# Moving the adjacency products and the mask between engines, and extra full matmuls, in a graph attention and expert kernel

## The chip, the cores and the metric

The kernel runs on one core of a Trainium2 chip. The metric is the device time of one execution in microseconds (us). The engines are TensorE (PE in the rows, its weight loads PEld), VectorE (DVE), ScalarE (ACT), GpSimd (POOL) and SyncE (SP), which here only issues DMAs.

## The reference, cut to what matters

There are 16 graphs of 512 nodes with 128 features, 8 heads of 16 and 8 experts, all in float32.

```
q, k, v  = heads(layernorm(x) @ Wq.T), ...
scores   = q @ k.T / 4 + log(adj + 1e-6)
x        = x + softmax(scores) @ v @ Wo.T + bo
p        = softmax(layernorm(x) @ router.T)          # top 2 of 8 experts, renormalised
x        = x + sum over the 2 of gate * w2(silu(w1 x') * w3 x')     # x' = layernorm(x)
```

Since exp(s + log(a + eps)) = exp(s) * (a + eps), the adjacency can enter in two ways: as a mask added to the scores ahead of the exponential, or as a factor multiplied to the weights behind it.

## The kernel before, in words

The first stage projects all graphs to q, k and v. The second, attention with the router, is the one that the change touches. The expert stage and the stage that combines the results follow.

Attention runs in windows, one per graph (`every_window`; windows 4 to 13 are a hardware loop of two windows each). In window b the scores and weights of graph b are made, the row maxima of graph b+1 (`maxima`), the output projection, residual and second norm of graph b-1 (`tail`), the router of graph b-2 (`route`) and the scatter of the rows of graph b-3 (`rows`). Window -1 holds maxima alone. A window has 16 slots. Slots 0 to 7 are the first four heads and 8 to 15 the others; of each eight, slots 0,1 belong to key tile 0, 2,3 to tile 1, 4,5 to tile 2 and 6,7 to tile 3. The layout is transposed: keys on partitions, 512 queries in the free dimension.

Per slot, TensorE computes two score matmuls (L1058) into the banks `ST`, ScalarE takes their exponentials into a slot of the ring `weights` (L796), and the adjacency enters by one of three ways: in a masked slot (0,1,4,8,9,12) TensorE adds the log of the adjacency as two parts (high and low, for float32 accuracy) with four matmuls against four times the identity (L1052) ahead of the scores; in slots 5 and 13 VectorE multiplies the weights with adjacency plus epsilon (L967); in the other eight GpSimd multiplies (L690) with an adjacency to which it had added epsilon once per graph (L714, `adj_ready`). ScalarE makes the log twice (L770 and L773), and VectorE subtracts for the low part (L842).

Also per slot, two matmuls (L1072) make scores of the next graph in the other orientation into `SM`, and VectorE reduces them to row maxima (L960). In every even slot four heads of values (L1018) are summed for the slot pair that lies four slots back. They wait for whichever engine made the product.

The tail shares one PSUM bank, `MISC`: turned maxima (L1027, slots 3 and 11), turned values (L1032, slots 5 and 13), turned attention (L1105, slot 7), output projection (L1111, slot 9), turned normed rows (L1148, slot 15), router (L1087, slot 1), ranks (L1120 to L1129, slot 11). The second norm is a chain: statistics on VectorE (L879, L884), log and exponential on ScalarE (L735, L739, `invert`), the shift -mean*rstd on VectorE (L889, `norm_shift`, at the end of slot 12), and four activations on ScalarE (L756, `norm`, slot 13) before the exponentials of slot 14. GpSimd scatters eight times per window (L700), behind its products of slots as `SCATTER_SLOTS` says.

Each engine runs its program in order, and waits on semaphores. SyncE issues in each window the stacks of the next graph's second heads (L176), the adjacency (L641), then the maxima's rows (L650), and the stacks again for the first heads of the graph after.

Of the kernel before, what the change touches and what calls it, by code (L numbers as in the profile page):

```python
# [22 lines left out]
F32 = mybir.dt.float32  # L23
# [6 lines left out]
P = 128  # L30
# [34 lines left out]
DVE_SLOTS = (5, 13)  # L65
# [52 lines left out]
def place(nc, ctx):  # L118
    m = Memory()

    def sb(name, shape, dt=F32):
        return ctx.enter_context(nc.sbuf_tensor(name, shape, dt))

    def sem(name):
        return ctx.enter_context(nc.semaphore(name))

    m.x = sb("x_all", [P, GRAPHS * TILES, HID])
    m.v = sb("v_all", [P, GRAPHS, TILES * HID])
    m.qs = sb("q_stack", [P, 4, DUO, NODES], F32R)
# [5 lines left out]
    m.mask = sb("log_adj_T", [P, 2, 2, 2, NODES], F32R)  # L135
# [396 lines left out]
def stage_attention(nc, ctx, m, adj_d, qk_d, rows_d, w13_d, w2_d):  # L532
# [20 lines left out]
    whole = sb("log_adj_whole", [P, 2, NODES])  # L553
# [10 lines left out]
    minus_mean = sb("ln2_minus_mean_rstd", [P, TILES])  # L564
# [116 lines left out]
    def gpsimd(pool):  # L681
# [4 lines left out]
        def product(b, u, s):  # L686
            if s == POOL_SLOTS[0]:
                pool.wait_ge(adj_ready, b + 1)
            pool.wait_ge(exp_ready, EXPS * b + 2 * s + 2)
            pool.tensor_tensor(ex[:, s % RING, :, :], ex[:, s % RING, :, :],  # L690
                               adj[:, u, s % HALF // 2, :].unsqueeze(1).to_broadcast([P, 2, NODES]),
                               ALU.mult).then_inc(made_pool, 1)
# [11 lines left out]
        def body(b, n, u, scores, maxima, tail, route, rows):  # L704
            v, nv = 1 - u, n + u
# [14 lines left out]
    def scalar(act):  # L720
# [31 lines left out]
        def norm(c, cn, cu):  # L752
            wait_alone(act, m, scattered[cu], 16 * TILES * TOP * cn)
            wait_alone(act, m, shift_ready, c + 1)
            for t in range(TILES):
                last = act.activation(xn[:, cu, t, 0:HID], m.x[:, c * TILES + t, :], ACT.Identity,  # L756
                                      bias=minus_mean[:, t:t + 1], scale=rstd[:, t:t + 1])
# [7 lines left out]

        def log_mask(b, n, u, k):

            if k == 0:
                wait_alone(act, m, adj_loaded[u], 16 * n + 16)
                act.activation(mask[:, u, 0, :, :], adj[:, u, 0::2, :], ACT.Ln, bias=eps[:, 0:1])  # L770
            if k == 1:
                wait_alone(act, m, mask_ready, b)
                act.activation(whole[:, :, :], adj[:, u, 0::2, :], ACT.Ln, bias=eps[:, 0:1]  # L773
# [9 lines left out]
        def body(b, n, u, scores, maxima, tail, route, rows):  # L783
            for s in range(SLOTS):
# [22 lines left out]
                if s == 3 and scores:  # L807
                    max_high(b, 1)
                if s == 8 and maxima:
# [7 lines left out]
                if s == 13 and tail:  # L817
                    norm(b - 1, n - (1 - u), 1 - u)
# [4 lines left out]
                if s in (11, 12) and tail:  # L823
                    invert(b - 1, s - 11)
# [6 lines left out]
    def vector(dve):  # L831
# [8 lines left out]
        def split_log(b, u):  # L840
            dve.wait_ge(log_whole, b + 1)
            dve.tensor_tensor(mask[:, u, 1, :, :], whole[:, :, :],  # L842
                              mask[:, u, 0, :, :].bitcast(F32), ALU.subtract
# [108 lines left out]
        def body(b, n, u, scores, maxima, tail, route, rows):  # L952
            for s in range(SLOTS):

                for half in (0, 1):
# [7 lines left out]
                    if half == 1 and scores and s in DVE_SLOTS:  # L963
                        if s == DVE_SLOTS[0]:
                            wait_alone(dve, m, adj_loaded[u], 16 * n + 16)
                        wait_alone(dve, m, exp_ready, EXPS * b + 2 * s + 2)
                        dve.scalar_tensor_tensor(  # L967
                            ex[:, s % RING, :, :],
                            adj[:, u, s % HALF // 2, :].unsqueeze(1).to_broadcast([P, 2, NODES]),
                            ADJ_EPS, ex[:, s % RING, :, :], ALU.add, ALU.mult).then_inc(made_dve, 1)  # L970
# [20 lines left out]
                    if tail and s == 12 and half == 0:  # L991
                        norm_shift(b - 1)
# [4 lines left out]
    def tensor(pe):  # L997
        def body(b, n, u, scores, maxima, tail, route, rows):
            v, nv = 1 - u, n + u

            def values(vb, vu, s):
# [9 lines left out]
                elif s in MASK_SLOTS:  # L1011
                    pe.wait_ge(exp_ready, EXPS * vb + 2 * s + 2)
# [23 lines left out]
            for s in range(SLOTS):  # L1036
                if scores:
# [10 lines left out]
                    for h in (0, 1):  # L1048
                        if masked:
                            wait_pos(pe, exp_ready, EXPS * b + 2 * s + h - 1)  # L1050
                            for part in (0, 1):
                                pe.matmul(ST[h], ident4[:, :], mask[:, u, part, kt // 2, :],  # L1052
# [9 lines left out]
                if maxima:  # L1062
# [6 lines left out]
                    wait_pos(pe, max_done, SLOTS * (b + 1) + s - 1)  # L1069
                    for h in (0, 1):  # L1070
# [70 lines left out]
                if s == 15 and tail:  # L1141
# [4 lines left out]
                    pe.wait_ge(xn_ready, b)  # L1146
# [426 lines left out]
```

## Time and profile before

| | us |
|---|---|
| median of 3 runs | 1065.6 (1061.67 to 1068.57) |
| the profiled execution | 1064.56 |
| its span, first to last instruction | 1062.8 |
| TensorE busy in the span | 892.1 |
| VectorE busy | 808.3 |
| GpSimd busy | 680.7 |
| ScalarE busy | 561.7 |

The profile is one execution. Busy times are unions of the instructions' times and say nothing of what waits for what; that is read from the timeline of each engine, where an idle stretch stands in brackets with the engine that ended it. The mean granted clock of TensorE over the span is 0.923 of full.

### The profile page before, as it was taken

The numbers are of one execution on the slowest core, as the hardware profiler recorded it, in microseconds if no ns is written. First come the engines' busy times: TensorE is split into PE (matmuls) and PEld (weight loads), VectorE is DVE, ScalarE is ACT, GpSimd is POOL, SyncE is SP. The second block draws the span as 40 slices with busy tenths as digits, with TensorE's granted clock in tenths as the row PEclk, the third lists the DMA queues.
The fourth block names the chain that finished last, engine by engine and source line by source line (L and its number), as shares of the span: only waits on it lengthen the run. The fifth ranks groups of instructions, "written<-read, shape, count | busy, mean of one in ns | idle before, by whom it ended". The sixth has DMA issues, their size and how long they took to land. (4 is left out here: it accounts for less than half of the span.)

```text
span 1062.8 us, 21786 instructions
## 1 busy us (share of the span) xinstructions
PE 892.1 (84%) x5634; PEld 556.6 (52%) x5634; DVE 808.3 (76%) x1791; ACT 561.7 (53%) x1181; POOL 680.7 (64%) x479
## 2 busy tenths in 40 slices
PE   5866999999989988999899989618999999999800
PEld 3542334444444443444344434218999999999800
DVE  7968768888778778777887783247888988998746
ACT  6541646777666667675767676403333333333334
POOL 4540656687788788877887888652555555555534
PEclk9995879999999999999999999758999999999955
DMA  5985122134223331323132210036777777777367
GB/s 180 331 278 183 64 77 94 52 101 111 86 61 105 90 100 55 113 88 95 60 114 85 71 61 19 25 118 197 217 215 215 223 216 213 218 221 218 124 223 255
DMA packets 76740, 148.13 MB, mean 139 GB/s; under 512 B 17312, under 2 KB 38560, under 8 KB 74656
## 3 DMA queue, kind: packets, MB, share of 16 engines
q1 hardware_dynamic: 68000, 129.73, 40.9%
q0 software_dynamic: 8704, 17.97, 4.8%
q8 instruction: 16, 0.26, 0.1%
q14 instruction: 20, 0.16, 0.1%
HBM read 106.99 MB, written 40.13 MB: 138 GB/s over the span
## 5 line engine op out<-in xcount | busy, mean ns | idle before, releaser
L690 POOL TENSOR_TENSOR weights<-weights,adj_T 128x1024 f32<-128x1024 f32 x128 | 306.2, 2415 | 124.6 <-ACT weights L796 123.3
L796 ACT ACTIVATE weights<-psum 128x512 f32<-128x512 f32 x512 | 277.7, 595 | 185.4 <-PE psum L1058 183.9
L960 DVE TENSOR_REDUCE minus_max<-psum 128x2 f32<-128x1024 f32 x256 | 307.9, 1218 | 78.4 <-PE psum L1072 76.9
L1239 POOL DMA_INDIRECT outs_by_choice<-block_out,row_of_result x144 | 158.7, 1102 | 141.7 <-issue 61.0
L1058 PE MATMUL psum<-q_stack,k_stack 50*128 50x512 f32 x512 | 163.3, 515 | 21.3 <-ACT weights L796 19.7
L1355 PE MATMUL psum<-block_T_parts,w_parts 128*128 128x256 f32 x1296 | 175.8, 290 | 4.1 <-DVE block_T_parts L1266 2.9
L1355 PEld LDWEIGHTS psum<-block_T_parts,w_parts 128*128 128x128 f32 x1296 | 160.7, 192 | 13.4 <-DVE block_T_parts L1266 8.1
L700 POOL DMA_INDIRECT rows_by_expert<-xn,row_index x128 | 136.8, 1069 | 34.5 <-issue 31.6
L1018 PE MATMUL psum<-weights,v_pad 128*32 128x512 f32 x1024 | 141.8, 627 | 16.1 <-POOL weights L690 16.0
L1058 PEld LDWEIGHTS psum<-q_stack,k_stack 50*128 50x128 f32 x512 | 63.3, 189 | 169.6 <-ACT weights L796 114.1
L1072 PE MATMUL psum<-k_stack,q_stack 48*128 48x512 f32 x512 | 130.8, 442 | 11.7 <-DVE minus_max L960 8.8
L1052 PE MATMUL psum<-log_adj_T,four_ident 128*128 128x512 f32 x384 | 124.2, 448 | 6.4 <-ACT weights L796 5.4
L1383 ACT COPY block_T<-psum 128x256 f32<-128x256 f32 x72 | 26.8, 372 | 181.5 <-PE psum L1344 174.8
L1368 PE MATMUL psum<-weights 128*128 128x128 f32 x864 | 108.4, 275 | 0.6 <-DVE weights L1296 0.6
L1368 PEld LDWEIGHTS psum<-weights 128*128 128x128 f32 x864 | 102.1, 192 | 0.8 <-DVE weights L1296 0.7
L1052 PEld LDWEIGHTS psum<-log_adj_T,four_ident 128*128 128x128 f32 x384 | 67.3, 202 | 55.8 <-ACT weights L796 44.5
L1296 DVE TENSOR_TENSOR weights<-weights,psum 128x768 f32<-128x768 f32 x72 | 68.7, 954 | 3.1 <-ACT weights L1391 2.6
L1072 PEld LDWEIGHTS psum<-k_stack,q_stack 48*128 48x128 f32 x512 | 56.8, 199 | 18.8 <-DVE minus_max L960 12.9
L1391 ACT ACTIVATE weights<-psum 128x768 f32<-128x768 f32 x72 | 58.7, 816 | 2.0 <-PE psum L1355 2.0
L1018 PEld LDWEIGHTS psum<-weights,v_pad 128*32 128x32 f32 x1024 | 20.5, 110 | 65.1 <-issue 38.5
L1470 DVE SCALAR_TENSOR_TENSOR results_of_choices<-results_of_choices,gates 128x128 f32<-128x128 f32 x64 | 28.1, 500 | 24.2 <-ACT results_of_choices L1460 24.1
L1344 PE MATMUL psum<-ident,block_rows 128*128 128x128 f32 x144 | 28.0, 277 | 20.1 <-DMA block_rows<-rows_by_expert 20.1
(143 smaller groups left out, 1062.9 us busy)
## 6 DMA issues: line engine op xcount, KB each, us to landing
qk_parts_dram<-weights SPq DMA_DIRECT2D x16, 1024.0 KB, 5.0
adj_T<-adjT SPq DMA_DIRECT2D x16, 1024.0 KB, 5.1
w_block<-w SPq DMA_DIRECT2D x36, 384.0 KB, 3.2
weights<-w SPq DMA_DIRECT2D x72, 192.0 KB, 2.6
weights<-w SPq DMA_DIRECT2D x36, 384.0 KB, 3.4
q_stack<-qk_parts_dram SPq DMA_DIRECT2D x192, 64.0 KB, 2.2
k_stack<-qk_parts_dram SPq DMA_DIRECT2D x192, 64.0 KB, 2.2
block_rows<-rows_by_expert SPq DMA_DIRECT2D x72, 130.0 KB, 3.0
```

Source lines behind the costliest of these rows:

```text
L690: pool.tensor_tensor(ex[:, s % RING, :, :], ex[:, s % RING, :, :], adj[:, u, s % HALF // 2, :].unsqueeze(1).to_broadcast([P, 2, NODES]), A ...
L700: pool.indirect_dma_start(rows_d[:, :], bass.IndirectOffsetOnAxis(ap=pos2[:, cu, t, k:k + 1], axis=0), xn[:, cu, t, :], None).then_inc(sca ...
L796: act.activation(ex[:, s % RING, h, :], ST[h], ACT.Exp, scale=DH ** -0.5).then_inc(exp_ready, 1)
L960: dve.tensor_reduce(mx[:, 2 * (1 - u) + g, col:col + HALF + 1:HALF], SM[s % 2], AX.X, ALU.max, negate=True).then_inc(max_done, 1)
L1018: last = pe.matmul(OT[32 * head:32 * head + 32, :], vp[:, vu, t, g * GROUP + head, :], ex[:, (s + j // 2) % RING, j % 2, :], start=(t == 0 ...
L1052: pe.matmul(ST[h], ident4[:, :], mask[:, u, part, kt // 2, :], start=(part == 0), stop=False)
L1058: pe.matmul(ST[h], ks[row:row + ROWS + SHIFTS, buf, pair, kt * P:(kt + 1) * P], qs[row:row + ROWS + SHIFTS, buf, pair, :], start=not maske ...
L1072: last = pe.matmul(SM[s % 2][:, h, :], qs[row:row + ROWS, buf, pair, qt * P:(qt + 1) * P], ks[row:row + ROWS, buf, pair, :], start=True, s ...
L1239: pool.indirect_dma_start(outs_d[:, :], bass.IndirectOffsetOnAxis(ap=dest[:, q, t:t + 1], axis=0), yr[:, q, t, :], None).then_inc(y_out[q] ...
L1296: dve.tensor_tensor(hid[:, q % 2, :, :], act1[:, q % 2, :, :], H[q % 2][:, :, BLOCK:2 * BLOCK], ALU.mult).then_inc(hid_ready, 1)
L1355: last = pe.matmul(H[q % 2][:, t, a * BLOCK:(a + 1) * BLOCK], w13_parts[:, q % 2, w, c:c + P], xT_parts[:, q % 2, x, :], start=(i == 0), s ...
L1368: last = pe.matmul(Y[:, t2 * P:(t2 + 1) * P], hid[:, (q - 1) % 2, t, t2 * P:(t2 + 1) * P], w2[:, (q - 1) % DEEP, t, :], start=(t == 0), st ...
```

## The change

Slots of key tile 0 (0,1,8,9) go to VectorE, and only those of tile 2 (4,5,12,13) stay masked. So the mask and its log cover one tile instead of two. VectorE's four products are put at its places slot 1 (both halves) and slot 10 (both halves). GpSimd no longer adds epsilon; ScalarE does it, one tile at a time, in slots 9 and 14 of the window before. The norm's shift moves from VectorE to ScalarE: the negated mean as a copy, then four columns scaled by rstd in slot 13; the four norm activations are split over slots 13 and 14. In each odd slot that is not masked (1,3,7,9,11,15) TensorE runs one more matmul, of four times the identity with a full k stack of 128 rows, into the bank `SM` that the maxima matmul overwrites right after; in window -1 it runs two such matmuls in every slot.

```diff
-DVE_SLOTS = (5, 13)
+DVE_SLOTS = (0, 1, 8, 9)
+PRODUCT_AT = {(1, 0): 0, (1, 1): 1, (10, 0): 8, (10, 1): 9}
+MASK_TILE = 2
...
             if s == POOL_SLOTS[0]:
-                pool.wait_ge(adj_ready, b + 1)
+                pool.wait_ge(adj_ready, 2 * b + 2)
...
-                if maxima and s == 5:
-                    wait_alone(pool, m, adj_loaded[v], 16 * nv + 16)
-                    pool.tensor_scalar(adj[:, v, 1::2, :], adj[:, v, 1::2, :], ADJ_EPS, 1.0,
-                                       ALU.add, ALU.mult).then_inc(adj_ready, 1)
...
+                act.activation(minus_mean[:, 0, :], mv[:, :, 0], ACT.Copy, scale=-1.0)
...
+            if k == 2:
+                act.wait_ge(rstd_ready, c + 1)
+                for t in range(TILES):
+                    last = act.activation(minus_mean[:, 1, t:t + 1], minus_mean[:, 0, t:t + 1],
+                                          ACT.Copy, scale=rstd[:, t:t + 1])
+                last.then_inc(shift_ready, 1)
...
-            for t in range(TILES):
+        def norm(c, cn, cu, k):
+            if k == 0:
+                wait_alone(act, m, scattered[cu], 16 * TILES * TOP * cn)
+                wait_alone(act, m, shift_ready, c + 1)
+            for t in (2 * k, 2 * k + 1):
...
+        def add_eps(u, t):
+            act.activation(adj[:, u, t, :], adj[:, u, t, :], ACT.Identity, bias=eps[:, 0:1]
+                           ).then_inc(adj_ready, 1)
...
-                act.activation(mask[:, u, 0, :, :], adj[:, u, 0::2, :], ACT.Ln, bias=eps[:, 0:1])
+                act.activation(mask[:, u, 0, :], adj[:, u, MASK_TILE, :], ACT.Ln, bias=eps[:, 0:1])
...
+                if s in (9, 14) and maxima:
+                    add_eps(1 - u, 1 if s == 9 else 3)
...
                 if s == 13 and tail:
-                    norm(b - 1, n - (1 - u), 1 - u)
+                    invert(b - 1, 2)
+                if s in (13, 14) and tail:
+                    norm(b - 1, n - (1 - u), 1 - u, s - 13)
...
-        def norm_shift(c):
-            dve.wait_ge(rstd_ready, c + 1)
-            dve.scalar_tensor_tensor(minus_mean[:, :], mv[:, :, 0], -1.0, rstd[:, :],
-                                     ALU.mult, ALU.mult).then_inc(shift_ready, 1)
...
-                    if half == 1 and scores and s in DVE_SLOTS:
-                        if s == DVE_SLOTS[0]:
+                    if scores and (s, half) in PRODUCT_AT:
+                        at = PRODUCT_AT[s, half]
+                        if at == DVE_SLOTS[0]:
                             wait_alone(dve, m, adj_loaded[u], 16 * n + 16)
-                        wait_alone(dve, m, exp_ready, EXPS * b + 2 * s + 2)
+                        wait_alone(dve, m, exp_ready, EXPS * b + 2 * at + 2)
...
                     wait_pos(pe, max_done, SLOTS * (b + 1) + s - 1)
+                    if not scores or (s % 2 == 1 and s not in MASK_SLOTS):
+
+                        if s == 0:
+                            pe.wait_ge(four_ready, 1)
+                        for h in (0,) if scores else (0, 1):
+                            pe.matmul(SM[s % 2][:, h, :], ident4[:, :], ks[:, buf, pair, :],
+                                      start=True, stop=True)
```

## Rows read from the trace of the kernel before

**Rows 1.** The page's busy shares, and busy time in the expert stage.

```profile
PE 892.1 (84%) x5634; PEld 556.6 (52%) x5634; DVE 808.3 (76%) x1791; ACT 561.7 (53%) x1181; POOL 680.7 (64%) x479
...
760.00:1000.00 240.00, 238.90 (x1959) 231.40 (x1958) 215.12 (x490) 89.41 (x185) 135.03 (x123) 1.00 0.72 214
```

**Rows 2.** TensorE's timeline: start us, us, work; where windows begin and end.

```profile
99.79 2.07 PE L1052 MATMUL psum<-log_adj_T,four_ident 128*128 128x512 f32 x4
...
134.76 1.18 PE L1052 MATMUL psum<-log_adj_T,four_ident 128*128 128x512 f32 x4 [0.55 <-ACT weights L796]
...
174.37 0.66 PE L1148 MATMUL psum<-ident,xn 128*128 128x128 f32 x4
...
207.90 0.66 PE L1148 MATMUL psum<-ident,xn 128*128 128x128 f32 x4
...
243.01 0.66 PE L1148 MATMUL psum<-ident,xn 128*128 128x128 f32 x4
...
638.86 0.66 PE L1148 MATMUL psum<-ident,xn 128*128 128x128 f32 x4
```

**Rows 3.** TensorE's timeline in window 5: slot 8, and the gaps of slots 10 and 15.

```profile
333.14 1.19 PE L1052 MATMUL psum<-log_adj_T,four_ident 128*128 128x512 f32 x4
334.26 0.50 PE L1058 MATMUL psum<-q_stack,k_stack 50*128 50x512 f32 x2
334.60 0.40 PE L1072 MATMUL psum<-k_stack,q_stack 48*128 48x512 f32 x2
...
340.84 1.06 PE L1018 MATMUL psum<-weights,v_pad 128*32 128x512 f32 x8 [1.30 <-POOL weights L690]
...
350.42 0.98 PE L1058 MATMUL psum<-q_stack,k_stack 50*128 50x512 f32 x2 [1.18 <-ACT weights L796]
```

**Rows 4.** VectorE's timeline, end of a loop window: shift, product, next reductions.

```profile
310.69 0.62 DVE L889 SCALAR_TENSOR_TENSOR ln_minus_mean_rstd<-ln_mean_var,ln_rstd 128x4 f32<-128x4 f32 x1
...
312.71 1.21 DVE L967 SCALAR_TENSOR_TENSOR weights<-adj_T,weights 128x1024 f32<-128x1024 f32 x1
313.84 2.35 DVE L960 TENSOR_REDUCE minus_max<-psum 128x2 f32<-128x1024 f32 x2
```

**Rows 5.** Timelines of VectorE, GpSimd and TensorE around 133 us.

```profile
133.35 3.34 DVE L967 SCALAR_TENSOR_TENSOR weights<-adj_T,weights 128x1024 f32<-128x1024 f32 x1
...
133.24 5.66 POOL L690 TENSOR_TENSOR weights<-weights,adj_T 128x1024 f32<-128x1024 f32 x2 [2.75 <-ACT weights L796]
...
137.97 0.80 PE L1072 MATMUL psum<-k_stack,q_stack 48*128 48x512 f32 x2 [1.61 <-DVE minus_max L960]
```

**Rows 6.** GpSimd's timeline: a scatter beside VectorE's product, epsilon, the products behind it.

```profile
331.54 1.81 POOL L700 DMA_INDIRECT rows_by_expert<-xn,row_index  x1 [0.30 <-issue]
...
334.67 1.33 POOL L714 TENSOR_SCALAR adj_T<-adj_T 128x1024 f32<-128x1024 f32 x1
336.09 4.70 POOL L690 TENSOR_TENSOR weights<-weights,adj_T 128x1024 f32<-128x1024 f32 x2
```

**Rows 7.** ScalarE's timeline: norm, small operations, a copy of 128x512.

```profile
311.54 1.65 ACT L756 ACTIVATE xn<-x_all,ln_minus_mean_rstd,ln_rstd 128x128 f32 x4 [0.76 <-DVE ln_minus_mean_rstd L889]
...
331.87 0.23 ACT L743 COPY top_probs_of_all<-top_probs 128x8 f32 x1
331.95 0.24 ACT L744 CAST xn<-top_experts 128x4 f32<-128x4 uint32 x1
...
335.77 0.62 ACT L762 COPY v_pad<-v_all 128x512 f32 x1
```

**Rows 8.** Busy us (PE, PEld, DVE, ACT, POOL), granted clock, DMA share, GB/s.

```profile
84.00:100.00 16.00, 10.50 (x28) 3.79 (x29) 15.64 (x15) 2.95 (x4) 1.05 (x1) 0.50 0.48 159
100.00:113.00 13.00, 12.40 (x33) 6.36 (x33) 6.36 (x7) 4.79 (x10) 4.10 (x2) 0.50 0.43 136
243.00:639.00 396.00, 363.19 (x2114) 164.07 (x2114) 310.47 (x606) 267.33 (x573) 318.01 (x188) 0.97 0.30 87
315.00:318.50 3.50, 3.50 (x12) 2.14 (x11) 1.19 (x2) 0.52 (x2) 3.50 (x2) 0.51 0.37 100
```

More of the change, by code:

```diff
@@ L134, in place @@
     m.adj_loaded = [sem(f"adj_loaded{u}") for u in (0, 1)]
-    m.mask = sb("log_adj_T", [P, 2, 2, 2, NODES], F32R)
+    m.mask = sb("log_adj_T", [P, 2, 2, NODES], F32R)
     m.vp = sb("v_pad", [P, 2, TILES, HEADS, 32])
@@ L552, in stage_attention @@
     eps = sb("adj_eps", [P, 1])
-    whole = sb("log_adj_whole", [P, 2, NODES])
+    whole = sb("log_adj_whole", [P, NODES])
     osb = sb("values_T", [P, NODES])
@@ L563, in stage_attention @@
     rstd = sb("ln2_rstd", [P, TILES])
-    minus_mean = sb("ln2_minus_mean_rstd", [P, TILES])
+    minus_mean = sb("ln2_minus_mean_rstd", [P, 2, TILES])
     xn = sb("xn2", [P, 2, TILES, WIDE])
@@ L704, in body @@
         def body(b, n, u, scores, maxima, tail, route, rows):
-            v, nv = 1 - u, n + u
             for s in range(SLOTS):
@@ L750, in row_numbers @@
             act.copy(pos2[:, cu, :, :], posf[:, :, :]).then_inc(pos_ready, 1)
-        def norm(c, cn, cu):
-            wait_alone(act, m, scattered[cu], 16 * TILES * TOP * cn)
-            wait_alone(act, m, shift_ready, c + 1)
-            for t in range(TILES):
+        def norm(c, cn, cu, k):
[3 more added lines that the diff above has]
+            for t in (2 * k, 2 * k + 1):
                 last = act.activation(xn[:, cu, t, 0:HID], m.x[:, c * TILES + t, :], ACT.Identity,
-                                      bias=minus_mean[:, t:t + 1], scale=rstd[:, t:t + 1])
+                                      bias=minus_mean[:, 1, t:t + 1], scale=rstd[:, t:t + 1])
             last.then_inc(xn_ready, 1)
@@ L769, in log_mask @@
                 wait_alone(act, m, adj_loaded[u], 16 * n + 16)
-                act.activation(mask[:, u, 0, :, :], adj[:, u, 0::2, :], ACT.Ln, bias=eps[:, 0:1])
+                act.activation(mask[:, u, 0, :], adj[:, u, MASK_TILE, :], ACT.Ln, bias=eps[:, 0:1])
             if k == 1:
                 wait_alone(act, m, mask_ready, b)
-                act.activation(whole[:, :, :], adj[:, u, 0::2, :], ACT.Ln, bias=eps[:, 0:1]
+                act.activation(whole[:, :], adj[:, u, MASK_TILE, :], ACT.Ln, bias=eps[:, 0:1]
                                ).then_inc(log_whole, 1)
@@ L822, in body @@
                     values_copy(b, 0)
-                if s in (11, 12) and tail:
-                    invert(b - 1, s - 11)
+                if s == 11 and tail:
+                    invert(b - 1, 0)
+                if s == 12 and tail:
+                    invert(b - 1, 1)
                 if s == 12 and route:
@@ L841, in split_log @@
             dve.wait_ge(log_whole, b + 1)
-            dve.tensor_tensor(mask[:, u, 1, :, :], whole[:, :, :],
-                              mask[:, u, 0, :, :].bitcast(F32), ALU.subtract
+            dve.tensor_tensor(mask[:, u, 1, :], whole[:, :],
+                              mask[:, u, 0, :].bitcast(F32), ALU.subtract
                               ).then_inc(mask_ready, 1)
@@ L962, in body @@
                                           ALU.max, negate=True).then_inc(max_done, 1)
-                    if half == 1 and scores and s in DVE_SLOTS:
-                        if s == DVE_SLOTS[0]:
+                    if scores and (s, half) in PRODUCT_AT:
+                        at = PRODUCT_AT[s, half]
+                        if at == DVE_SLOTS[0]:
                             wait_alone(dve, m, adj_loaded[u], 16 * n + 16)
-                        wait_alone(dve, m, exp_ready, EXPS * b + 2 * s + 2)
+                        wait_alone(dve, m, exp_ready, EXPS * b + 2 * at + 2)
                         dve.scalar_tensor_tensor(
-                            ex[:, s % RING, :, :],
-                            adj[:, u, s % HALF // 2, :].unsqueeze(1).to_broadcast([P, 2, NODES]),
-                            ADJ_EPS, ex[:, s % RING, :, :], ALU.add, ALU.mult).then_inc(made_dve, 1)
+                            ex[:, at % RING, :, :],
+                            adj[:, u, at % HALF // 2, :].unsqueeze(1).to_broadcast([P, 2, NODES]),
+                            ADJ_EPS, ex[:, at % RING, :, :], ALU.add, ALU.mult).then_inc(made_dve, 1)
                     if route and s == 1:
@@ L990, in body @@
                         normalise(b, 0, half)
-                    if tail and s == 12 and half == 0:
-                        norm_shift(b - 1)
         every_window(body)(dve)
@@ L1010, in values @@
                     pe.wait_ge(exp_ready, EXPS * vb + 2 * (s + 1) + 2)
-                elif s in MASK_SLOTS:
-                    pe.wait_ge(exp_ready, EXPS * vb + 2 * s + 2)
+                elif s in DVE_SLOTS:
                     pe.wait_ge(made_dve, N_DVE * vb + DVE_SLOTS.index(s + 1) + 1)
@@ L1051, in body @@
                             for part in (0, 1):
-                                pe.matmul(ST[h], ident4[:, :], mask[:, u, part, kt // 2, :],
+                                pe.matmul(ST[h], ident4[:, :], mask[:, u, part, :],
                                           start=(part == 0), stop=False)
@@ L1145, in body @@
                         pe.wait_ge(rank_read, b - 1)
-                    pe.wait_ge(xn_ready, b)
+                    pe.wait_ge(xn_ready, 2 * b)
                     for t in range(TILES):
```

## The prediction

> **What bounds the kernel now.** I read the page's shares first, then TensorE's timeline by window, and then the other engines where TensorE stands. On the page TensorE is busiest with 84% of the span. The expert stage (760 to 1000 us) has TensorE 239 of 240 us busy and isn't touched by the change [rows 1]. What remains is the attention loop, from 99.8 us to about 674 us. I call the work of one graph a window and start it at slot 0. Window 0 lasts from 99.79 to 134.76 (35.0 us); window 1 to the turning matmuls at 174.37 (39.6); windows 4 to 14 lie between 243.01 and 638.86, which is 395.85 / 11 = 36.0 us each; window 2 took 33.5 and window 3 35.1 [rows 2].
>
> In a loop window TensorE is almost without a gap. A masked slot pays four matmuls of the mask, 1.12 us from the first of them to the scores (333.14 to 334.26), so 0.28 each; scores and maxima matmuls take 0.34 us a pair. Two gaps stand out: 1.30 us before the values of slot 10, ended by GpSimd, and 1.18 us before the scores of slot 15, ended by ScalarE [rows 3]. Behind such a gap, the same one a window earlier, the clock falls: it is granted at 0.51 of full (the 1.2 GHz level) from 315.0 to 318.5 [rows 8]. The stretch 243 to 639 has a mean of 0.97: 0.03 x 396 = 12 us lost, about 1 us a window. So the bound is TensorE's own order of work, with two waits and a lower clock behind one of them. VectorE (310 of 396 us) and GpSimd (318) have some 20% left [rows 8].
>
> **The change, part by part, for a loop window.**
> *Mask matmuls.* Masked slots go from 0,1,4,8,9,12 to 4,5,12,13: 8 matmuls fewer x 0.28 = -2.3 us on TensorE's path [rows 3].
> *Extra matmuls.* Slots 1,3,7,9,11,15 get one each, full rows and 512 columns like the mask's: 6 x 0.28 = 1.7 us. Those of slots 7 and 15 mostly lie where TensorE would wait for ScalarE's exponentials, so I count +1.2.
> *VectorE.* Four products instead of two. One costs 1.13 us from start to start (312.71 to 313.84) [rows 4], so +2.3. The log's low part halves (1.1 to 0.6: -0.5) and the norm's shift goes (0.55 from 310.69 to the next start) [rows 4]. Sum +1.2 on 28.2 us (310.47 / 11), so VectorE has 29.4 us of work. Where is it late? Products of slots 0 and 1 sit ahead of the reduction of slot 2 and of the router's step that frees the shared bank, which the turning matmul of slot 3 waits for: walking the order of the program from the durations above, TensorE waits 0.4 us there. Products of slots 8 and 9 come behind ten reductions, the residual and the statistics; the values of slot 12 need them: 0.4 us more. Together +0.8 (0 to 2).
> *GpSimd.* The epsilon goes: 1.33 us just ahead of products 6 and 7, which start when it ends [rows 6]. This is the work that the 1.30 us gap waits for. But TensorE also arrives earlier, and the first scatters can slip, so I earn half: -0.6 (0 to -1.3).
> *ScalarE.* Two epsilon additions of 128x512, each like the copy of that size (0.62); against them the two logs of 128x1024 become half as large: even. The negated mean and four shift columns cost what small operations do there, 0.10 from start to start (331.87 to 331.95 for one) [rows 7]: +0.5. Before the exponentials of slot 14 ScalarE stood 0.76 us for VectorE's shift and then ran four norms of 1.65 [rows 7]. Now the shift is its own work and only two norms (0.8) come ahead of slot 14, two behind it. The wait in slot 15 shrinks, but the turning matmuls of slot 15 now wait for the second pair: -0.6 net (0 to -1.2).
> *Clock.* With that gap smaller and a full matmul inside slot 15, I take the falls of these windows as gone: -0.9 of the 1 us (0 to -1.0; a fall in every window would be +0.8, next section).
> *DMA.* SyncE's order is unchanged. The adjacency's load is issued by the same events as before; ScalarE's log comes a little earlier than before in its window, but behind it now stands a masked slot, whose four matmuls hide up to 1 us of lateness: 0.
> *A port.* At 133.24 GpSimd starts a product and at 133.35 VectorE starts one; VectorE's takes 3.34 us instead of 1.21, and GpSimd's next waits in turn (5.66 for two, against 4.70 elsewhere) [rows 4 to 6]. So one of two such operations waits until the other is through. TensorE then stood 1.61 us [rows 5]. Against scatters it is GpSimd that pays: 1.81 us for a pair member with VectorE's product beside it [rows 6]. In the new order products 8 and 9 fall where GpSimd begins 10 and 11 (some 22 us into the window by my walk). If one is caught for a whole GpSimd product, it costs 2.1 us; if scatters stand there, nothing. I take +0.9 (0 to 4).
> The Trainium skill states the same of the two engines' shared ports (SBUF — State Buffer, "SBUF: two separate sides"): a VectorE operation with two SBUF inputs and a GpSimd operation exclude one another, for the whole instruction. By that, the trace agrees (3.34 against 1.21 us).
> Sum: -2.3 + 1.2 + 0.8 - 0.6 - 0.6 - 0.9 + 0.9 = -1.5. I take 34.4 us for a window (36.0 before), 1.6 x 11 = -17.6.
>
> **The other windows,** all with 34.4: window 3 -0.7; window 2 +0.9 (it ran without scatters, without the gap and at full clock, so it has little to give); window 1 -5.2 (its port meeting and the low clock behind it should not recur in that form). Window 15 has no maxima: -1. Before window 0, sixteen slots hold maxima alone, one per 1.13 us at VectorE's pace (15.64 of 16 us busy), and the clock is at 0.50 although TensorE was busy 10.50 of 16 us; it stays there until 113 us [rows 8]. Two full matmuls per slot at 0.28 fit into 1.13 beside 0.34, so this stretch keeps its length, and I expect full clock at the start of window 0. There 12.40 us of TensorE's work ran at half clock [rows 8]; ScalarE's pace holds part of what full clock would give, so -4.5 (0 to -6).
> The Trainium skill (TensorE: Matmul & The Clock Gate, "Why this matters for your kernels") ties the drop to idle gaps between bursts of matmuls. By that, matmuls with gaps as short as these would have kept the clock and the extra ones would bring nothing: the sum would lose the 4.5 us and give 1041, which lies in rival A and takes 0.05 of its chance. The trace differs, with 0.50 at two thirds busy, and I go by the trace.
>
> Total: -17.6 - 0.7 + 0.9 - 5.2 - 1.0 - 4.5 = -28.1. The profiled execution took 1064.56 us, its span 1062.8; the median of the runs is 1065.6, 1 us more, which I neglect. **1064.6 - 28.1 = 1036.5, so 1037 us.**
>
> **Rivals.**
> A. *As above*, 1025 to 1050: chance 0.40.
> B. *The port is never contested and the waits stay hidden.* A window is then TensorE's own work, 33.0 us: -3.0 x 11 = -33, windows 1 to 3 -6.6, -0.5, -2.1, window 0 -5, window 15 -1: 1064.6 - 48 = 1016. For it: in windows 4 to 14 the present products meet only scatters. Against: twice as many products. 0.12.
> C. *Slower: VectorE becomes the bound through the port.* Place: its products 8 and 9 behind GpSimd's 10 and 11. Price: 2.1 us each less 0.4 of slack, +3.8 on 33.5 (my window without port waits) = 37.3, so +1.3 x 11 = 14, windows 2 and 3 +6.0, window 1 -2.3, start -4: 1064.6 + 14 = 1078. It decides from 2.6 us of such waits in a window, which is more than one whole product caught. For it: VectorE's 29.4 us of 33.5 leaves little to catch up with. Against: GpSimd's scatters lie between its product pairs, and a wait of TensorE at slot 10 moves GpSimd later, behind VectorE's. 0.15.
> D. *The clock falls in every window*, since plain slots now stand six in a row: +1.7 (3.5 us at half) on 34.4, so 36.1: 11 x 0.1 = +1, window 3 +1, window 2 +2.6, window 1 -3.5, start -4: 1062. Against: the low stretches of before start behind gaps, never inside an unbroken run of plain slots [rows 3, 8]. 0.18.
> E. *The extra matmuls do not do what they are for*: the stretch before window 0 stays at half clock. A slot then takes 2 x 0.5 + 0.6 = 1.6 us instead of 1.13, 16 x 0.47 = +7.5, and the 4.5 are lost: 1037 + 12 = 1049. 0.10.
> The remaining 0.05 is spread.
>
> **How the numbers follow.** The likeliest is A's 1037. The range 1016 to 1064 holds A, most of E and D, and B down to its own value; C lies outside. A measurement of this kernel tells about 1% (10.7 us) from no change: faster means below 1055. Faster: A 0.40, B 0.12, E 0.10, a part of D 0.05, rest 0.02 = 0.69. Same: the rest of D, the edge of C and of the rest = 0.17. Slower: C = 0.14.
>
> **What would show it.** In the changed profile: 256 mask matmuls instead of 384 and 122 of the new ones, of 0.4 us each; a clock at full from 84 to 113 us; windows of 34 to 35 us by the turning matmuls of slot 15; no wait of ScalarE for the shift; VectorE's products mostly at 1.21 us, a few at 2 to 3.4. Wrong would be: products with a mean over 2 us and values of slot 12 waiting for VectorE (C), half clock in every window (D), or a window still at 36 us with TensorE waiting for GpSimd at slot 10.

## The result, and the profile after

The changed kernel takes 1200.8 us (median of 4 runs, 1187.6 to 1207.4) against 1064.3 us for the kernel before: ratio 1.123, with a 95% interval of 1.117 to 1.129. All ratios and intervals here compare the fast runs alone and leave out a run that is more than 1.5% above the fastest of its kernel, here the one of 1207.4. It was forecast at 1037 us; the slower rival C had the right direction and 1078. The profiled execution has a span of 1196.0 us.

The page after, busy us and instructions of each engine, and two of its costliest groups (the two numbers behind the bar are busy us and mean ns of one). They answer to [rows 1] and [rows 4 to 6]:

```profile
PE 989.1 (83%) x5628; PEld 594.0 (50%) x5628; DVE 908.9 (76%) x1807; ACT 584.9 (49%) x1293; POOL 673.0 (56%) x463
...
L978 DVE SCALAR_TENSOR_TENSOR weights<-adj_T,weights 128x1024 f32<-128x1024 f32 x64 | 129.1, 2020 | 1.2 <-ACT weights L805 1.2
...
L1083 PE MATMUL psum<-k_stack,four_ident 128*128 128x512 f32 x122 | 62.2, 531 | 28.5 <-DVE minus_max L970 27.3
```

TensorE has six matmuls fewer than before and is busy 97 us longer. The mean of VectorE's products is 2.0 us instead of 1.3, for the same work.

TensorE's timeline after, the turning matmuls that end windows 1, 3 and 14, beside [rows 2]:

```profile
183.90 0.66 PE L1163 MATMUL psum<-ident,xn 128*128 128x128 f32 x4
...
271.96 0.63 PE L1163 MATMUL psum<-ident,xn 128*128 128x128 f32 x4
...
770.60 0.63 PE L1163 MATMUL psum<-ident,xn 128*128 128x128 f32 x4
```

Before they stood at 174.4, 243.0 and 638.9 us. So 10 us are lost by the end of window 1, another 19 in windows 2 and 3, and 103 in windows 4 to 14, which now take 498.6 / 11 = 45.3 us each instead of 36.0. The end of the span is 133 us later, so all that comes behind window 14 loses some 1.5 us.

After, busy us (PE, PEld, DVE, ACT, POOL), granted clock, DMA share and GB/s, of the stretch before window 0, of windows 4 to 14, and of 7 us behind one stall:

```profile
84.00:100.00 16.00, 13.62 (x50) 5.79 (x49) 14.93 (x15) 3.35 (x6) 0.00 (x0) 1.00 0.55 180
272.00:770.60 498.60, 435.87 (x2090) 190.82 (x2091) 388.14 (x617) 283.38 (x650) 311.95 (x177) 0.83 0.24 69
431.00:438.00 7.00, 6.09 (x23) 3.05 (x23) 5.45 (x9) 1.08 (x2) 2.20 (x3) 0.54 0.13 38
```

Beside [rows 8] this splits a window's 9.3 us. TensorE was busy 363.19 / 11 = 33.0 us a window and is busy 435.87 / 11 = 39.6: 6.6 more with the same number of matmuls, and the clock alone accounts for that (0.17 x 498.6 - 0.03 x 396 = 73 us, 6.6 a window). The other 2.7 us are idle time, 3.0 before and 5.7 after. The first line has the full clock before window 0, as forecast; other kernels with the same extra matmuls there did not have it (experiment 8).

What starts it is in the timelines of VectorE, GpSimd and TensorE of one loop window (start us, us, work; in brackets the idle time before it and what ended it). VectorE:

```profile
425.46 5.25 DVE L857 TENSOR_TENSOR log_adj_T<-log_adj_whole,log_adj_T 128x512 fp32r<-128x512 f32 x1
...
438.37 2.44 DVE L978 SCALAR_TENSOR_TENSOR weights<-adj_T,weights 128x1024 f32<-128x1024 f32 x1
...
441.02 3.09 DVE L978 SCALAR_TENSOR_TENSOR weights<-adj_T,weights 128x1024 f32<-128x1024 f32 x1
```

GpSimd:

```profile
425.46 4.70 POOL L692 TENSOR_TENSOR weights<-weights,adj_T 128x1024 f32<-128x1024 f32 x2
...
437.36 2.37 POOL L692 TENSOR_TENSOR weights<-weights,adj_T 128x1024 f32<-128x1024 f32 x1 [4.50 <-ACT weights L805]
440.06 2.97 POOL L692 TENSOR_TENSOR weights<-weights,adj_T 128x1024 f32<-128x1024 f32 x1 [0.33 <-ACT weights L805]
```

TensorE:

```profile
431.90 0.80 PE L1083 MATMUL psum<-k_stack,four_ident 128*128 128x512 f32 x1 [3.16 <-DVE minus_max L970]
...
444.17 1.06 PE L1026 MATMUL psum<-weights,v_pad 128*32 128x512 f32 x8 [2.46 <-DVE weights L978]
```

The log's low part is 0.7 us of work. It starts together with GpSimd's products 6 and 7, and ends 5.25 us later: it has waited for both, as no gap was left between them. TensorE waits 3.16 us for the reduction behind it, and the clock falls (0.54 in the third line above). Product 8 waits for GpSimd's product 10 to end (437.36 + 2.37 = 439.73), runs 1.1 us, and makes product 11 take 2.97; product 9 waits for that. The values of slot 12 then wait 2.46 us. Over the run the low part took 0.7 to 5.3 us, 4.4 or more in 7 of 16 windows; product 9 took 3.1 in all windows from 1 to 14. Products 0 and 1 took 1.2 us in windows 2 to 14: three of VectorE's five such operations of a window meet GpSimd there.

### The profile page after: what moved, and what is told of

Same layout as the page of the kernel before. It is cut to its first block and busy times, and to the rows that moved or that the text cites. A ratio compares the mean times of both kernels' runs of the same rounds, so it can differ in the third digit from the quotient of the medians.

```text
span 1196.0 us, 21891 instructions
## 1 busy us (share of the span) xinstructions
PE 989.1 (83%) x5628; PEld 594.0 (50%) x5628; DVE 908.9 (76%) x1807; ACT 584.9 (49%) x1293; POOL 673.0 (56%) x463
## 5 line engine op out<-in xcount | busy, mean ns | idle before, releaser
L692 POOL TENSOR_TENSOR weights<-weights,adj_T 128x1024 f32<-128x1024 f32 x128 | 327.9, 2578 | 273.5 <-ACT weights L805 273.2
L1026 PE MATMUL psum<-weights,v_pad 128*32 128x512 f32 x1024 | 165.2, 723 | 48.8 <-DVE weights L978 45.3
L1066 PE MATMUL psum<-q_stack,k_stack 50*128 50x512 f32 x512 | 167.3, 556 | 7.9 <-ACT weights L805 7.7
L702 POOL DMA_INDIRECT rows_by_expert<-xn,row_index x128 | 128.8, 1006 | 36.1 <-issue 32.6
L1087 PE MATMUL psum<-k_stack,q_stack 48*128 48x512 f32 x512 | 137.3, 501 | 2.5 <-DVE minus_max L970 2.5
L978 DVE SCALAR_TENSOR_TENSOR weights<-adj_T,weights 128x1024 f32<-128x1024 f32 x64 | 129.1, 2020 | 1.2 <-ACT weights L805 1.2
L1060 PE MATMUL psum<-log_adj_T,four_ident 128*128 128x512 f32 x256 | 97.6, 515 | 2.6 <-ACT weights L805 2.6
L1083 PE MATMUL psum<-k_stack,four_ident 128*128 128x512 f32 x122 | 62.2, 531 | 28.5 <-DVE minus_max L970 27.3
L1060 PEld LDWEIGHTS psum<-log_adj_T,four_ident 128*128 128x128 f32 x256 | 54.6, 239 | 50.9 <-issue 25.2
L874 DVE RECIPROCAL row_sum_inverse<-psum 128x16 f32<-128x16 f32 x32 | 8.2, 258 | 74.7 <-PE psum L1040 71.5
```

Of the source, the lines that this page charges most:

```text
L702: pool.indirect_dma_start(rows_d[:, :], bass.IndirectOffsetOnAxis(ap=pos2[:, cu, t, k:k + 1], axis=0), xn[:, cu, t, :], None).then_inc(sca ...
L978: dve.scalar_tensor_tensor(ex[:, at % RING, :, :], adj[:, u, at % HALF // 2, :].unsqueeze(1).to_broadcast([P, 2, NODES]), ADJ_EPS, ex[:, a ...
L1026: last = pe.matmul(OT[32 * head:32 * head + 32, :], vp[:, vu, t, g * GROUP + head, :], ex[:, (s + j // 2) % RING, j % 2, :], start=(t == 0 ...
L1060: pe.matmul(ST[h], ident4[:, :], mask[:, u, part, :], start=(part == 0), stop=False)
L1066: pe.matmul(ST[h], ks[row:row + ROWS + SHIFTS, buf, pair, kt * P:(kt + 1) * P], qs[row:row + ROWS + SHIFTS, buf, pair, :], start=not maske ...
L1087: last = pe.matmul(SM[s % 2][:, h, :], qs[row:row + ROWS, buf, pair, qt * P:(qt + 1) * P], ks[row:row + ROWS, buf, pair, :], start=True, s ...
```

## The experiments

Theory P: VectorE's operations with two inputs from the on-chip memory and GpSimd's products exclude each other, and the change put three of VectorE's (the low part, products 8 and 9) where GpSimd multiplies in the loop; the clock falls behind the stalls. All ratios are to the kernel before, with 95% intervals.

**1. Only one input.**

```diff
-  dve.scalar_tensor_tensor(ex[at], adj[...], ADJ_EPS, ex[at], ALU.add, ALU.mult)
+  dve.tensor_reduce(flat, flat.unsqueeze(2), AX.X, ALU.max)      # flat: ex[at] as 1024 columns
-  dve.tensor_tensor(mask[:, u, 1, :], whole, mask[:, u, 0, :], ALU.subtract)
+  dve.tensor_reduce(mask[:, u, 1, :], whole.unsqueeze(2), AX.X, ALU.max)
```

> The changed kernel with VectorE's five two-input operations per window (four products, the log's low part) replaced by reductions over an axis of length one: same shape written, one input from the on-chip memory. Left out: the factor of the adjacency for key tile 0, and the low part holds the whole log. Theory P (VectorE's two-input operations and GpSimd's products exclude each other; in the changed trace products 8 and 9 take 2.3 and 3.07 us instead of 1.21 and the low part 1.5 to 5.25 instead of 0.68, and the clock falls behind those stalls): all of them take 1.2 and 0.7 us, windows go from 45 us to 34 to 36, total 1020 to 1060 us. Rival Q (the order on VectorE: products 8 and 9 behind ten reductions and the residual, whatever a product takes): windows stay over 41 us, total over 1140.

Measured: 1084.4 us, 1.018 (1.014 to 1.023). All products took 1.2 us and all low parts 0.7. 116 of the 136 us are gone, and Q falls: order and amount of VectorE's work were the same. It is 24 us above P's upper bound. Windows at full clock took 35.4 us; behind falls 37.7 to 42.2. Busy and clock of one low stretch, and of 6 us ahead of another:

```profile
249.00:266.00 17.00, 17.00 (x59) 6.77 (x58) 9.62 (x21) 7.54 (x16) 11.12 (x8) 0.50 0.39 117
...
400.00:406.00 6.00, 5.88 (x39) 3.12 (x41) 4.25 (x4) 4.12 (x9) 5.50 (x4) 1.00 0.50 133
```

TensorE is busy all of 17 us and stays at the 1.2 GHz level. These are slots 0 to 3, plain now, and slot 4; the clock is back at the start of the masked slot 5. In the kernel before, slots 0 and 1 were masked and a fall at the same place lasted 3.5 us [rows 8]. The second row is a thing that theory P has no place for: the clock falls at 406.04, in the plain slot 2, with TensorE busy 5.88 of the 6 us ahead of it. Another fall, at 443.59, is the same. So not every fall needs a stall.

**2. The low part alone with one input.** The edit is the second half of the first one.

> The changed kernel with only the log's low part made by a one-input operation (it then holds the whole log; products as changed). Theory P: its excess over 0.68 us in the changed trace is 0.8 us in some windows and 3.7 to 4.6 in others, 2.6 on the mean of 15, so -39 us directly and up to -60 with the lower clock behind the long ones: 1140 to 1165 us. If the low part's wait is covered by others, or products 6 and 7 now meet something else: 1185 to 1205.

Measured: 1181.6 us (1166.1 to 1189.8), 19 us below the changed kernel and between the two ranges; its spread is as wide as that gain, so the 19 is rough. Products 8 and 9 carried on colliding: in the loop product 8 took 2.2 to 5.3 us, and product 9 took 3.1 wherever product 8 took 2.2 or 2.3.

**3. The products alone with one input.**

> The changed kernel with only VectorE's four products made one-input (the adjacency left out for key tile 0); the log's low part as changed. All five one-input gave 1084 us, the low part alone 1182 of 1201. Theory P1 (the products carry most of it and the low part's collision goes with them, since VectorE comes early enough): 1085 to 1105 us. Theory P2 (each collision is enough to keep most of the loss, as both lie in series in the window: 4 us of the low part in every window when the products no longer delay GpSimd): 1120 to 1160 us.

Measured: 1103.8 us, 1.037 (1.032 to 1.043): 97 us of the 136. So 97 and the rough 19 add up to the 116. P1's number holds but not its reason: the low part still took 4.5 us in 6 windows.

**4. Without the extra matmuls.** The condition ahead of them becomes `if False`.

> The changed kernel without any of the extra full matmuls. Rival R (they cost TensorE 62 us and wait ahead of the maxima for VectorE): total falls below 1150 us. Theory P: they stand where TensorE waits for VectorE anyway and are neither cause nor cure; without them the clock is lower (under 0.80 mean in the attention stage against 0.84): 1190 to 1230 us. The stretch before window 0 is at half clock again.

Measured: 1185.3 us, 1.116 (1.112 to 1.119), 15 us less; this interval just meets that of the changed kernel. They are no cure and at most a small cost; P's range missed the sign of their balance, and R falls. The clock did not drop without them either: 0.83 in windows 4 to 14, as with them. Before window 0 it is at 0.50 again, as said.

**5. Without them, and with one input.** Experiments 1 and 4 together.

> The changed kernel with VectorE's two-input operations made one-input (adjacency left out for key tile 0, low part holds the whole log) and without the extra full matmuls. With the extra ones it took 1084 us, windows 35.4 at full clock and up to 42.2 behind a fall of the clock that lasted 17 us through the plain slots. Theory W (the extra matmuls cost 0.6 us each and do not prevent the falls): 1055 to 1080 us, full-clock windows 33 to 34. Rival X (without them plain slots at half clock never get back, more and longer low stretches): 1085 to 1130 us, mean clock under 0.88.

Measured: 1058.0 us, 0.992 (0.989 to 0.995), so W. The extra matmuls cost 26 us here. Windows at full clock took 33.9 us, 2.1 less than before; but two falls took 20.5 us each and made windows of 44.3:

```profile
405.00:426.00 21.00, 20.55 (x75) 9.24 (x75) 10.57 (x24) 9.84 (x21) 14.28 (x10) 0.51 0.36 107
```

So even without the collisions the new slots gain almost nothing. With the old slots and all else the same, but VectorE's two-input operations left as they are, experiment 10 took 1050.0 us.

**6. Everything but the new slots,** on the kernel before.

> The kernel before with everything of the change but the new assignment of slots: the norm's shift on ScalarE and the norm in two halves, epsilon on ScalarE, the extra matmuls in slots 3, 5, 7, 11, 13, 15 and before window 0. Theory P (only the added two-input work and its places are to blame): faster than before, 1030 to 1055 us, since the gap of slot 15 and the wait for GpSimd at slot 10 shrink and the stretch before window 0 keeps its clock; windows 34.5 to 35.5. Rival S (taking GpSimd's epsilon away moves its products 6 and 7 onto VectorE's low part, 4 us a time): some windows over 39 us, total 1080 to 1130.

Measured: 1143.1 us, 1.074 (1.072 to 1.076). Rival S, against my expectation, and 13 us above its range. VectorE, GpSimd and TensorE in one window:

```profile
359.33 5.30 DVE L854 TENSOR_TENSOR log_adj_T<-log_adj_whole,log_adj_T 128x1024 fp32r<-128x1024 f32 x1
```

```profile
358.82 4.72 POOL L690 TENSOR_TENSOR weights<-weights,adj_T 128x1024 f32<-128x1024 f32 x2
```

```profile
365.82 0.80 PE L1083 MATMUL psum<-k_stack,q_stack 48*128 48x512 f32 x2 [2.85 <-DVE minus_max L967]
```

Without epsilon GpSimd begins product 6 half a microsecond before the low part comes; the low part took 5.3 us in all of the last 12 windows. In the kernel before, the epsilon stood just there, and the low part started 0.8 us ahead of it (334.67 [rows 6]):

```profile
333.89 1.22 DVE L842 TENSOR_TENSOR log_adj_T<-log_adj_whole,log_adj_T 128x1024 fp32r<-128x1024 f32 x1
```

**7. The same, with the low part moved to where GpSimd scatters.**

```diff
-  if maxima and (s, half) == (6, 1):
+  if maxima and (s, half) == (5, 1):
       split_log(b + 1, 1 - u)
```

> The kernel with the three parts (norm, epsilon, extra matmuls) and VectorE's low part moved from behind reduction 6 to behind the product of slot 5, where GpSimd scatters. Theory P: the low part takes 1.2 us again and its 4 us and the fall of the clock behind it go: 1143 falls to 1060 to 1085 us (the rest above 1050 are the extra matmuls). Rival V (the price stays, since another two-input operation or the epsilon's place on ScalarE carries it): 1120 to 1145.

Measured: 1079.0 us, 1.013 (1.010 to 1.017): P. One small operation's place is worth 64 us.

**8. The parts alone,** on the kernel before: the norm, the extra matmuls, epsilon.

> The kernel before with only the norm's shift on ScalarE (negated mean, four columns) and the norm split over slots 13 and 14. Theory P: ScalarE no longer waits 0.76 us for VectorE, the gap of slot 15 shrinks from 1.2 to about 0.6 us and fewer falls of the clock follow it: 1045 to 1062 us. Rival: the small operations and the second half of the norm only move the wait to the turning matmuls of slot 15: 1062 to 1072.

Measured: 1050.4 us, 0.986 (0.983 to 0.988). TensorE's gap in slot 15 is 0.58 us (1.18 before [rows 3]), and the clock of the loop, 0.97 before, no longer falls:

```profile
243.00:625.00 382.00, 354.04 (x2105) 158.68 (x2104) 303.27 (x594) 273.35 (x624) 316.15 (x188) 1.00 0.30 90
```

> The kernel before with only the extra full matmuls. They cost 0.6 us each from start to start in the traces of the changed kernels (352.86 to 354.15 for scores, extra matmul and maxima, against 0.68 without it), 6 a window. Theory P: four of them lie on TensorE's path, +2 us a window, against the falls of the clock saved (1 us a window) and 5 us at the start: 1070 to 1090 us. Rival T (they stand in gaps and keep the clock): 1045 to 1060.

Measured: 1096.5 us, 1.028 (1.024 to 1.032): P on the direction, 6 us above its range. The falls of the clock were not saved: ten in windows 4 to 14, against six before. Here the stretch before window 0 did not have the full clock, although TensorE's program of that stretch is that of the changed kernel:

```profile
84.00:100.00 16.00, 16.00 (x36) 6.64 (x35) 11.83 (x10) 2.70 (x3) 1.05 (x1) 0.50 0.48 160
```

This kernel also shows that epsilon, with one input, holds VectorE too. GpSimd's and VectorE's timelines:

```profile
314.87 1.05 POOL L714 TENSOR_SCALAR adj_T<-adj_T 128x1024 f32<-128x1024 f32 x1
...
315.33 1.66 DVE L842 TENSOR_TENSOR log_adj_T<-log_adj_whole,log_adj_T 128x1024 fp32r<-128x1024 f32 x1
```

The low part starts 0.5 us behind epsilon, takes 1.66 us instead of 1.22, and ends 1.07 us after epsilon has: it waited for it. But epsilon takes 1.05 us, and two products take 4.7.

> The kernel before with only epsilon moved from GpSimd to ScalarE. Theory P: in the trace of before VectorE's low part started 0.8 us ahead of GpSimd's epsilon (333.89 against 334.67); without epsilon GpSimd's products 6 and 7 start there. If VectorE stays ahead, windows lose the wait at slot 10: 1045 to 1060 us. If it falls behind, the low part takes 5.3 us as in the kernel with three parts, and windows go to 39 to 42: 1110 to 1150 us. I expect the second, 60 to 40, as GpSimd's chain also gets earlier. Rival U (the lost time of the kernel with three parts came from the extra matmuls or the norm, not from epsilon): no low part over 2.5 us and 1050 to 1066.

Measured: 1048.3 us, 0.983 (0.979 to 0.987). The low part stayed ahead in all loop windows but one (3.1 us), so the likelier half of my expectation fell. It is close. VectorE's and GpSimd's timelines:

```profile
327.86 1.22 DVE L844 TENSOR_TENSOR log_adj_T<-log_adj_whole,log_adj_T 128x1024 fp32r<-128x1024 f32 x1
```

```profile
328.60 5.05 POOL L690 TENSOR_TENSOR weights<-weights,adj_T 128x1024 f32<-128x1024 f32 x2
```

VectorE is 0.7 us ahead and GpSimd pays 0.35 us. In experiment 6 it was 0.5 us behind and paid 4.1. What shifted the two against each other there are the extra matmuls: experiment 6 without them, and nothing else changed, is the first kernel of experiment 10, where no low part of the loop is caught. It took 1050.0 us against 1143.1.

**9. The new slots without the rest of GpSimd's relief:** the changed kernel without extra matmuls, epsilon on GpSimd again.

> The changed kernel without extra matmuls and with epsilon back on GpSimd: the new assignment of slots and the norm's part remain. Theory P: the low part (now 0.7 us of work) is back beside scatters or the epsilon and takes under 2 us; products 8 and 9 still meet GpSimd's 10 and 11 (2.3 and 3.1 us), and the low clock behind: windows 39 to 43, total 1110 to 1160 us. Rival Y (only the low part's collision mattered): under 1090 us.

Measured: 1117.9 us, 1.052 (1.047 to 1.056), in range but not as described: most loop windows had products of 1.2 us. Three had one product of 4.5 to 6.4 us, and such a stall came to this (TensorE's timeline):

```profile
444.38 1.93 PE L1029 MATMUL psum<-weights,v_pad 128*32 128x512 f32 x8 [4.50 <-DVE weights L981]
```

Windows without a stall or fall took 34.3 us, others up to 44.3; the loop's mean clock was 0.90. So with the new slots, too, the same operations collide in some windows and not in others.

**10. A better kernel.** The norm's part and epsilon, old slots, no extra matmuls.

> The kernel before with the norm's part and epsilon on ScalarE, slots as before, no extra matmuls. Alone they gave 1050 and 1048 us. Theory P: if VectorE's low part stays ahead of GpSimd's products 6 and 7, the gains add: windows 33.2 to 34.2, 1030 to 1042 us. If it falls behind in the loop (as with the extra matmuls, 5.3 us each time): 1090 to 1120 us.

Measured: 1050.0 us, 0.986 (0.982 to 0.990). No low part was caught in the loop, and still the gains (15 and 17 us) do not add. TensorE's timeline has a new wait in slot 15:

```profile
314.45 0.63 PE L1153 MATMUL psum<-ident,xn 128*128 128x128 f32 x4 [0.74 <-ACT xn L760]
```

> The same with VectorE's low part placed behind the product of slot 5, beside GpSimd's scatters. Theory P: no low part above 2.5 us in the loop, gains add whatever the neighbour does: 1028 to 1042 us, faster than both given kernels.

Measured: 1064.4 us, 0.998 (0.996 to 1.001). The low part took 1.2 us in the loop, as said, but nothing was gained; the wait above is still there, and windows 1 and 2 took 6.0 and 4.6 us more than before. In those two nothing is scattered yet, and the moved low part took 3.4 us, where it had taken 2.3 and 2.0 before. The move helps only where there is a collision to avoid.

```diff
-  if s in (9, 14) and maxima:
+  if s in (9, 10) and maxima:
       add_eps(1 - u, 1 if s == 9 else 3)
```

> The kernel before with the norm's part and epsilon on ScalarE, the second epsilon addition in slot 10 instead of slot 14. With slot 14 it took 1050 us and TensorE waited 0.7 us for the norm's second half ahead of the turning matmuls, behind epsilon's 0.6 us. Theory P: without it that wait and the falls of the clock behind it go, windows 33.5 to 34.2, 1030 to 1043 us. Rival Z (another resource bounds them, GpSimd's chain or SyncE's loads): 1046 to 1053 us again.

Measured: 1044.4 us (1035.2 to 1048.9), 0.979 (0.974 to 0.984), between the two ranges. Epsilon's 0.7 us no longer stands ahead of the norm's second half; the wait is gone, and windows 4 to 14 took 33.6 to 34.0 us but for two, of 36.9 and 35.5. In the first of these the low part was caught after all, for 5.4 us. This is the fastest kernel of the study, 2.1% below the one before. Its lead over epsilon alone (0.983) lies inside the intervals.

## Why the prediction was wrong

**The port (the step that failed).** The mechanism was read from one row [rows 5] and rival C used it, but the term was +0.9 us a window with a range of 0 to 4. Windows 4 to 14 took 37.7 us on the mean without the meetings of VectorE's and GpSimd's operations (experiment 1) and 45.3 with them: 7.6 us a window, with the falls of the clock behind them. Its work fell short in three places. It asked only of products 8 and 9; the low part, also with two inputs, was counted as 0.5 us saved and cost 0.8 to 4.6. It took one GpSimd product as the longest hold; products 6 and 7 run back to back and hold for both, 4.7 us. And in C it priced only the waits: 1.2 + 1.9 us for products 8 and 9 and 3.1 on the mean for the low part are 6 us of VectorE's time a window, while TensorE's idle time grew by 2.7. The larger part of the window's 9.3 us, 6.6, came through the clock, and C had no term for it. C's signs are in the trace: products with a mean of 2.0 us, and values of slot 12 that wait 2.46 us for VectorE.

The whole of a window: 33.5 us in my walk without the port, 1.9 that the walk missed even at full clock (35.4, experiment 1), 2.3 for falls of the clock without meetings (37.7), 7.6 for the meetings.

**The clock.** "Falls gone, -0.9" was wrong by sign and size for the whole change: windows 4 to 14 had the clock at 0.5 for 1.9 us each before, on the mean, and for 15.2 after. Two things stand behind this. The first is the stalls: in these windows in all 17 waits of TensorE of 2.4 to 3.7 us, or within 2 us behind them, the clock falls (in 15 of 20 in experiment 4). The second is rival D's. Five of the 22 falls begin with no wait over 0.6 us in the 6 us before them, three of them the longest (17.1 us); and without any meeting 6.2 us a window at 0.5 remain (experiment 1). The argument against D, that no fall starts inside an unbroken run of plain slots, did not hold: two of experiment 1 do.

D priced a low stretch at 3.5 us, the value of [rows 8], where masked slots followed; in the changed kernel they lasted 3.4 to 17.1 us, in experiment 5 up to 20.5. Each stretch of 17 us or more in windows 2 to 14 of the changed kernel and of experiments 1 and 5 begins around slot 15, covers the plain slots 0 to 3 and ends at the masked slots 4 and 5. But some of 3.4 and 6.8 us end in plain slots. That the masked slots bring the clock back is therefore argued from these rows and not shown; a run that moves them alone was not made.

In experiments 1 and 8 (extra matmuls) TensorE was busy 17.00 of 17.00 and 16.00 of 16.00 us at a clock of 0.50. The Trainium skill (TensorE: Matmul & The Clock Gate, "Why this matters for your kernels") ties drops of the clock to idle gaps between bursts of matmuls. The waits of 2.4 to 3.7 us agree with that in kind; these two stretches, and the two falls of experiment 1 behind busy matmuls, do not, and the measurement decides.

**GpSimd's epsilon, -0.6.** Alone it gave 17 us, 1.2 in a loop window. But its time was also a cover: it stood between the low part and products 6 and 7. The prediction counted its absence as a gain alone and did not ask what it lets start.

**The extra matmuls, +1.2.** One was priced like a mask matmul, 0.28 us. TensorE's timeline after:

```profile
410.89 0.52 PE L1066 MATMUL psum<-q_stack,k_stack 50*128 50x512 f32 x2
411.34 0.49 PE L1083 MATMUL psum<-k_stack,four_ident 128*128 128x512 f32 x1
411.76 0.50 PE L1087 MATMUL psum<-k_stack,q_stack 48*128 48x512 f32 x2
412.19 1.06 PE L1102 MATMUL psum<-routerT,xn_T 128*128 128x8 f32 x8
```

Scores, extra, maxima: 1.30 us, against 0.68 without it [rows 3]. So one costs 0.6, 3.7 a window. In full-clock windows the run with them is 35.4 - 33.9 = 1.5 us longer; with the clock, 26 us in all (experiments 1 and 5). What they cost hangs on what they shift: 15 us in the changed kernel (experiment 4), and 93 with the old slots, norm and epsilon as changed (experiments 6 and 10), where they push the low part behind GpSimd.

**The norm's shift.** The gap of slot 15 shrank as said (1.18 to 0.58). Alone the part gave 15 us, 1.1 in a loop window; 0.9 of that is the clock, which was at 0.5 for 1.9 us of a window before and not at all in this run. So "falls gone, -0.9" came true here, without the rest of the change, and -0.6 for the shift itself was too much. The small columns cost more than the +0.5. ScalarE's timeline after:

```profile
448.95 0.84 ACT L741 ACTIVATE ln_minus_mean_rstd<-ln_minus_mean_rstd,ln_rstd 128x1 f32<-128x1 f32 x4
450.01 0.88 ACT L761 ACTIVATE xn<-x_all,ln_minus_mean_rstd,ln_rstd 128x128 f32 x2 [0.21 <-ACT ln_minus_mean_rstd L741]
```

1.06 us for the four columns with the wait for the last of them. And the second epsilon, counted as even, stands in slot 14 ahead of the norm's second half (experiment 10).

**The mask matmuls, -2.3.** No run has this term alone, so it is not shown. A window without collisions or extra matmuls took 33.9 us at full clock (experiment 5); my walk without the port gave 33.5 with 1.2 for extra matmuls in it, so 32.3 for the same window, 1.6 too little. (The terms also add up to 34.5 us for a window, not the 34.4 that was taken.) **DMA, 0:** one late load is seen in the window shown, ScalarE's log waits 1.65 us for the adjacency at 421.22; TensorE's gap there is 0.40. **Before window 0:** the clock was at full in the changed kernel's profile, up to 107.3 us, and in that of experiment 3. Rival E's case, 0.50 throughout, occurred in experiments 1, 2, 6 and 8; in experiment 7 the clock fell at 93.4, inside the stretch. So two of seven profiles with these matmuls had the full clock, and that it held is luck as much as forecast. The gain of 4.5 us is not seen either way, since window 0 had VectorE's products of 3.4 us: window 1 ended 9.5 us later than before, where 9.7 less was forecast.

## What to carry to other kernels

Before adding work to VectorE beside a busy GpSimd, list every VectorE operation with two inputs from the on-chip memory and every GpSimd operation that reads it, lay both lists on one time axis, and price a meeting at the whole unbroken run of the other engine. Work that is taken off such an engine moves everything behind it earlier, into what it kept apart. And where the clock of TensorE has fallen, look at what stands next in the order: a low stretch that began around slot 15 lasted 3.4 us each time where two masked slots came next (the kernel before), and up to 20.5 us, 17 or more in 8 of 13 cases, where four plain ones did (the changed kernel, experiments 1 and 5). That is 1.7 us lost against 8.5 to 10. These are rows side by side, not a run that moves the slots alone.

## What the hardware showed that I had not expected

- An operation of VectorE of 0.7 us held for 5.3 us by two GpSimd products with no gap between them.
- The one-input epsilon held VectorE as well: the low part took 1.66 us behind it, 1.22 ahead of it (experiment 8).
- TensorE busy 17.00 of 17.00 us at the 1.2 GHz level, and falls of the clock behind 6 us with TensorE busy 5.88 (experiment 1).
- The same sixteen slots before window 0, two full matmuls in each, at a clock of 1.00 in the changed kernel (TensorE busy 13.62 of 16 us) and 0.50 in experiment 8 (16.00 of 16). In experiment 7 the clock was 1.00 on entry and fell at 93.4 us: these matmuls neither kept it nor raised it in every profile.
- A full matmul between two pairs of half-height ones costs 0.6 us, twice its own spacing of 0.28.
